# A vision tower with routed experts: results added onto the output by indirect DMAs, and the experts' weights split ahead, during attention

## The chip, the cores and the metric

One core of a Trainium2 chip runs the whole program in one launch. The metric is the device time of that launch in microseconds (us). Three runs of the kernel before took 516.57, 517.81 and 518.07 us; the median is 517.81.

## What is computed

32 images of 3 x 96 x 96 are cut into 36 patches each; with two class rows that makes 38 tokens of 256 numbers, 1216 tokens in all. Everything is float32.

```python
h = patches @ tok_W + b;  h = [cls_tok, class_token, h] + pos_emb      # 38 tokens per image
h = h + attention(layernorm(h))         # 16 heads of 64, causal within an image, then w_u, b_u
x = layernorm(h)
p = softmax(x @ W_router);  keep the 2 largest of 8, scaled to sum 1   # weights w[token, expert]
for e in range(8):
    y = (silu(x @ W_gate[e] + b_gate[e]) * (x @ W_up[e] + b_up[e])) @ W_out[e] + b_out[e]
    h = h + w[:, e] * y                 # only the 2 chosen experts have w != 0
```

## The kernel before

Every large matmul is made of three (hi x hi, hi x lo, lo x hi) of numbers in float32r. So each matrix is split: ScalarE copies it to float32r (the `h` tile: Wqh, Wgh, hTh), another engine subtracts that from the original (the `l` tile: Wql, Wgl, hTl).

**Attention.** The tokens are worked on in 4 groups of 8 images, each as three blocks of 114, 114 and 76 tokens (NS). `turn_steps` writes one order of steps for all engines; each engine's `turn(T, g)` walks through it and issues its own part of each step. FIRST embeds group 0. LOOP (three times, g = 0 to 2) does attention for group g and embeds group g+1. LAST does attention for group 3. In a turn there are 12 quarter-blocks of scores: at step t come S(t) (TensorE scores; VectorE row maximum L1369 and nmax L1373; ScalarE exponentials, "exp", L822), PT(t-2) (transposes L1006, copies L832), AV(t-3) (L1019; reciprocal and product on VectorE L1382, L1389), and beside them x(t-1) (patch transposes L918 on TensorE, copies L791 and L792 on ScalarE, subtractions L1335 and L1337 on VectorE), values v, OT, embedding (emb, embedded, ln1), projection (proj, projected, ln2) and the routing of the group before (choose 0 to 5, rank, place). choose 0 to 3 find the two experts of each token; choose 4 and 5, at steps 6 and 7, compute its two weights into wst; place computes the row of each token in its expert's region of the DRAM tensor Xs, and GpSimd writes the normalized rows there (L659). Matmul results rotate over five PSUM banks and transposes over three: `mm_free` and `tp_free` make TensorE wait until the use before of a bank has been taken.

**Start.** SP loads the images, three small class and bias rows, w_q and w_v; ScalarE issues the loads of tok_W, of the class and position rows (L755, L756), and then w_k and w_u (L757, L758). VectorE adds the position rows (L1329) before the first embedded block. SP also writes 3584 KB of zeros into Ys (L579).

**H** keeps all 12 blocks of the residual in SBUF until the end.

**Experts.** Each expert's rows are cut into blocks of 128; with this input there are 23 blocks, of 2 or 3 to each expert. VectorE computes the table of counts and first blocks (tab, L1441 to L1452), and each engine reads it into registers. For a block: SP loads xs (L608), TensorE transposes it (`rows`, L1123), ScalarE and VectorE make bTh and bTl, TensorE makes gate and up (L1140), VectorE gsum, usum and hid (L1489 to L1494), ScalarE the silu (L873), TensorE transposes hid (L1147), hTh (ScalarE L877) and hTl follow, and `outputs` (L1133) runs one block later, then add_bo (L1484), and ScalarE stores ysb to the block's rows of Ys (L882). There are two slots for an expert's gate and up weights. When an expert is done, ScalarE copies two parts of the weights of the expert after next to float32r (L860), VectorE the third (L1473), GpSimd subtracts all three (L676) and issues the load of 1.5 MB for the expert two further on (L493); ScalarE issues the biases (L501). The weights of experts 0 and 1 are split in the last attention turn ("split").

**End.** VectorE has computed, for each token, its two row numbers in Ys (posy_i, L1456 to L1467). GpSimd gathers the 12 blocks for the lower chosen expert and then the 12 for the higher one:

```python
wait_first(pool, s_yst, done * 16 + 17)     # L733: k = 0 after the experts before the last, k = 1 after all
pool.indirect_dma_start(out=gath[k][0:n, b, :], out_offset=None, in_=Ys, in_offset=...)      # L736
dve.scalar_tensor_tensor(out=H[..], in0=gath[..], scalar=wst[..], in1=H[..], op0=mult, op1=add)   # L1523
```

SP stores each block of H once both have been added.

## Time and profile before

| | |
|---|---|
| median of the runs | 517.81 us |
| the profiled execution | 519.46 us, its span 517.5 us |
| busy: TensorE, VectorE, ScalarE, GpSimd | 424.4, 278.2, 206.6, 168.1 us |
| mean granted TensorE clock | 0.928 |
| DMA | 45.15 MB, mean 87 GB/s |

The profile takes one execution. A view that lists the chain of waits follows the work that ended last backwards; the timeline lists instructions with the idle time before them and what ended it; windows give busy time in a stretch. Engines are PE (TensorE; PEld its weight loads), DVE (VectorE), ACT (ScalarE), POOL (GpSimd), SP; a q behind the name is the engine's queue of issues. L12 is line 12 of the kernel before. Buffer numbers are left out of names, and a name can be that of a tile that lies at the same place.

### The profile page before, as it was taken

The numbers are of one execution on the slowest core, as the hardware profiler recorded it, in microseconds if no ns is written. First come the engines' busy times: TensorE is split into PE (matmuls) and PEld (weight loads), VectorE is DVE, ScalarE is ACT, GpSimd is POOL, SyncE is SP. The second block draws the span as 40 slices with busy tenths as digits, with TensorE's granted clock in tenths as the row PEclk, the third lists the DMA queues.
The fourth block names the chain that finished last, engine by engine and source line by source line (L and its number), as shares of the span: only waits on it lengthen the run. The fifth ranks groups of instructions, "written<-read, shape, count | busy, mean of one in ns | idle before, by whom it ended". The sixth has DMA issues, their size and how long they took to land.

```text
span 517.5 us, 10147 instructions
## 1 busy us (share of the span) xinstructions
PE 424.4 (82%) x3032; PEld 371.5 (72%) x3032; DVE 278.2 (54%) x842; ACT 206.6 (40%) x534; POOL 168.1 (32%) x153
## 2 busy tenths in 40 slices
PE   1559999999999999999999998416999998999400
PEld 1458888997889988898988888315787876788300
DVE  3373374741565722666523664462677775777432
ACT  0427663435752436753435555201334442442100
POOL 3033022200051200042100447153067194552874
PEclk9979999999999999999999997756999998999855
DMA  7970021000110000010600120157354565332334
GB/s 198 361 279 8 6 84 31 4 2 2 59 56 4 0 1 1 1 49 8 236 1 1 35 87 11 28 159 262 99 172 126 188 193 189 96 82 64 93 97 119
DMA packets 29969, 45.15 MB, mean 87 GB/s; under 512 B 6016, under 2 KB 21025, under 8 KB 29790
## 3 DMA queue, kind: packets, MB, share of 16 engines
q1 hardware_dynamic: 13654, 19.20, 11.3%
q0 software_dynamic: 7824, 15.21, 9.8%
q10 hardware_dynamic: 8456, 10.36, 6.6%
q8 instruction: 12, 0.20, 0.1%
q14 instruction: 23, 0.19, 0.1%
HBM read 32.48 MB, written 12.22 MB: 86 GB/s over the span
## 4 chain that ended last, share of the span: by engine, by line
PE 60%; issue 13%; DMA 8%; POOL 7%; DVE 6%; ACT 3%; SPq 1%; ACTq 1%; POOLq 0%; DVEq 0%
PE bank L909 13%; PE bank L911 11%; PE bank L910 11%; PE bank L995 8%; PE bank L1019 5%; POOL raws L736 5%; DMA pos<-in_L_tok_pos_emb_dram 4%; PE bank L1006 3%; DMA xs<-Xs 3%; PE bank L1147 2%; PE bank L990 2%; DVE hid L1494 1%; PE bank L1031 1%; PE bank L918 1%; PE bank L1123 1%
## 5 line engine op out<-in xcount | busy, mean ns | idle before, releaser
L659 POOL DMA_INDIRECT Xs<-xn,pos_i x30 | 33.8, 1127 | 124.9 <-DVE pos_i L1283 117.3
L1369 DVE TENSOR_REDUCE rowmax<-bank 114x4 f32<-114x456 f32 (+1 forms) x48 | 27.6, 576 | 55.6 <-PE bank L995 53.6
L822 ACT ACTIVATE PP<-bank,nmax 114x114 f32<-114x114 f32 (+1 forms) x192 | 50.5, 356 | 7.8 <-DVE nmax L1373 7.4
L995 PE MATMUL bank<-KT,QT 64*114 64x114 f32 (+1 forms) x384 | 45.8, 259 | 0.0
L995 PEld LDWEIGHTS bank<-KT,QT 64*114 64x114 f32 (+1 forms) x384 | 37.8, 165 | 10.7 <-issue 10.7
L1019 PE MATMUL bank<-V,PP 114*114 114x65 f32 (+1 forms) x384 | 41.3, 251 | 0.2 <-ACT PP L832 0.2
L1019 PEld LDWEIGHTS bank<-V,PP 114*114 114x114 f32 (+1 forms) x384 | 38.8, 171 | 0.3 <-ACT PP L832 0.3
L676 POOL TENSOR_TENSOR Wgl<-raws,Wgh 128x1024 fp32r<-128x1024 f32 x8 | 19.2, 2394 | 58.2 <-ACT Wgh L860 53.6
L736 POOL DMA_INDIRECT raws<-Ys,posy_i x24 | 28.8, 1202 | 16.5 <-issue 16.5
L811 ACT ACTIVATE V<-bank 114x512 f32<-114x512 f32 (+1 forms) x24 | 14.3, 597 | 47.5 <-PE bank L911 47.5
L832 ACT ACTIVATE PP<-bank 114x456 f32<-114x456 f32 (+1 forms) x48 | 24.4, 509 | 20.0 <-PE bank L1006 19.8
L909 PE MATMUL bank<-Wuh,OTh 128*114 128x256 f32 (+1 forms) x96 | 29.1, 303 | 1.9 <-DVE OTl L1207 1.9
L909 PE MATMUL bank<-Woh,hTh 128*128 (+1 forms) x96 | 29.1, 303 | 1.5 <-DVE hTl L1498 1.5
L877 ACT ACTIVATE hTh<-bank 128x512 fp32r<-128x512 f32 x23 | 13.8, 599 | 39.5 <-PE bank L1147 39.5
L911 PE MATMUL bank<-Wuh,OTl 128*114 128x256 f32 (+1 forms) x96 | 28.5, 297 | 0.0
L910 PE MATMUL bank<-Wul,OTh 128*114 128x256 f32 (+1 forms) x96 | 28.5, 297 | 0.0
L686 POOL TENSOR_TENSOR rstd<-veps,minus_half 114x1 f32<-114x1 f32 (+1 forms) x12 | 7.6, 631 | 64.4 <-DVE veps L1305 64.4
L873 ACT ACTIVATE gact<-gsum 128x512 f32<-128x512 f32 x23 | 14.4, 627 | 33.4 <-DVE gsum L1489 33.4
L910 PE MATMUL bank<-Wol,hTh 128*128 (+1 forms) x96 | 27.2, 283 | 0.0
L911 PE MATMUL bank<-Woh,hTl 128*128 (+1 forms) x96 | 27.2, 283 | 0.0
L918 PE MATMUL bank<-ident,Xr 112*128 112x112 f32 x72 | 12.9, 301 | 15.4 <-DVE Xr L1295 9.5
L1006 PE MATMUL bank<-ident,PP 114*114 114x114 f32 (+1 forms) x192 | 25.3, 254 | 0.0
(201 smaller groups left out, 1264.0 us busy)
## 6 DMA issues: line engine op xcount, KB each, us to landing
Ys<-zero SPq DMA_DIRECT2D x1, 3584.0 KB, 20.6
X<-in_x_dram SPq DMA_DIRECT2D x24, 144.0 KB
raws<-in_L_ffn_W_gate_dram POOLq DMA_DIRECT2D x6, 512.0 KB, 4.4
raws<-in_L_ffn_W_up_dram POOLq DMA_DIRECT2D x6, 512.0 KB, 5.1
raws<-in_L_ffn_W_out_dram POOLq DMA_DIRECT2D x6, 512.0 KB, 6.5
Ys<-ysb ACTq DMA_DIRECT2D x24, 128.0 KB, 1.7
xs<-Xs SPq DMA_DIRECT2D x23, 128.0 KB, 2.1
bgu<-in_L_ffn_b_gate_dram ACTq DMA_DIRECT2D x6, 256.0 KB, 3.9
```

The lines of the kernel that those rows point to most:

```text
L659: pool.indirect_dma_start(out=Xs, out_offset=bass.IndirectOffsetOnAxis(ap=pos_i[0:NS[s], k, s:s + 1], axis=0), in_=xn2[0:NS[s], s, :], in_ ...
L676: pool.tensor_tensor(lo, raw[k][:, j * 1024:(j + 1) * 1024], hi.bitcast(F32), ALU.subtract).then_inc(s_wlo, 1)
L736: pool.indirect_dma_start(out=gath[k][0:n, b, :], out_offset=None, in_=Ys, in_offset=bass.IndirectOffsetOnAxis(ap=posy_i[0:n, b // NSUB, k ...
L822: ins = act.activation(Pr[0:n, r, h * n:(h + 1) * n], T.bank_of(("S", i))[0:n, h * n:(h + 1) * n], ACT.Exp, bias=nmax[0:n, r, h:h + 1], sc ...
L832: act.activation(PT[0:n, r, 0:4 * n], T.bank_of(use)[0:n, 0:4 * n], ACT.Copy).then_inc(s_tpact, 1)
L909: pe.matmul(dst, a_hi, b_hi, start=first, stop=False)
L910: pe.matmul(dst, a_hi, b_lo, start=False, stop=False)
L911: return pe.matmul(dst, a_lo, b_hi, start=False, stop=last)
L995: ins = pe.matmul(dst[0:n, h * n:(h + 1) * n], QT[r, half * 4 + h, t], KT[r, half * 4 + h, t], start=False, stop=(h == 3))
L1006: ins = pe.transpose(T.bank_of(use)[0:n, h * n:(h + 1) * n], Pr[0:n, r, h * n:(h + 1) * n], ident[0:n, 0:n])
L1019: ins = pe.matmul(T.bank_of(use)[0:n, h * (HD + 1):(h + 1) * (HD + 1)], PT[0:n, r, h * n:(h + 1) * n], V[0:n, s, (half * 4 + h) * 2 + par, :],
L1369: dve.tensor_reduce(rowmax[0:n, r, :], T.bank_of(use)[0:n, 0:4 * n].rearrange("p (h k) -> p h k", h=4), AX.X, ALU.max).then_inc(s_rm, 1)
```

## The change

- **Output.** Ys, the gathers, their products, wst, posy and the 12 final stores go. SP stores each block of H to the output as soon as it is projected; H is a ring of two groups. Each row of Xs gets 16 more columns: the token's 8 expert weights and its number. SP loads these for each block into iw behind xs. hid is multiplied by the row's weight, add_bo becomes bias x weight + y, and GpSimd adds each block's 128 rows onto the output by an indirect DMA, each after the one before has landed (an odd number of blocks gets one more, whose row numbers are all out of bounds).
- **Weights.** Experts 2 to 7 are split in the three LOOP turns: 12 pieces a turn (36 in all) of 128 x 512 numbers pass through three slots. SP loads a piece, ScalarE copies it to float32r, VectorE subtracts in place, SP stores both halves (512 KB) to the DRAM tensor WS. In the experts' stage there are three slots; ScalarE issues the loads of both halves (3 MB) for expert e+3 after expert e, SP those of expert 2 in the last turn and the biases.
- **Start.** SP issues all four attention weights, and the Ys zeros are gone. The order of the first steps is changed.
- **Routing.** choose 4 is moved to step 4 of a turn and writes the weights beside the rows; choose 5 is gone. hot and posf keep one turn only.

```diff
-                if t < 4:
+                if t < 5:
                     add("choose", t)
...
-                if t in (6, 7):
-                    add("choose", t - 2)
...
                 if t in split_at:
                     add("split", split_at.index(t))
+                if t < PIECES and following:
+                    add("piece", t)
...
-        first_steps += [("embedded", 0), ("ln1", 0), ("embedded", 1), ("ln1", 1), ("embedded", 2),
+        first_steps += [("embedded", 0), ("embedded", 1), ("ln1", 0), ("embedded", 2), ("ln1", 1),
                         ("xT", 0), ("ln1", 2), ("xT", 1), ("xT", 2)]
...
+        def store_piece(eng, n):
+
+            e, i = 2 + n // NPIECE, n % NPIECE
+            eng.wait_ge(s_plo, n + 1)
+            eng.dma_start(WS[e, :, :, i * PIECE:(i + 1) * PIECE].rearrange("a p n -> p a n"),
+                          pieces[:, n % RING].rearrange("p (a n) -> p a n", a=2)).then_inc(s_pst[n % RING], 16)
+
+        def load_weights(eng, e):
+            k = e % 3
+            for i, done in enumerate((s_wg[k], s_wp[k])):
+                eng.dma_start(Wgp[k][:, :, i * 1024:(i + 1) * 1024].bitcast(F32),
+                              WS[e, :, :, i * 1024:(i + 1) * 1024].rearrange("a p n -> p a n")).then_inc(done, 16)
+            eng.dma_start(Wo[:, e, :, :].bitcast(F32), WS[e, :, :, 2048:3072].rearrange("a p n -> p a n")).then_inc(s_wo[k], 16)
...
-            load_w(sp, 0)
-            load_w(sp, 2)
+            for n in range(4):
+                load_w(sp, n)
...
-            sp.dma_start(Ys.rearrange("(b p) e -> p b e", p=P),
...
+            def piece(g, t):
+                n = g * PIECES + t
+                store_piece(sp, n)
+                if n + RING < (GROUPS - 1) * PIECES:
+                    load_piece(sp, n + RING)
...
-                    sp.dma_start(xs[:], Xs[bass.ds(row, P), :]).then_inc(s_xs, 16)
+                    sp.dma_start(xs[:], Xs[bass.ds(row, P), 0:EMB]).then_inc(s_xs, 16)
+                    sp.wait_ge(s_iw, j * 16 + 16)
+                    sp.wait_ge(s_pads, 1)
+                    sp.dma_start(iw[:, bass.ds(j + 1, 1), :].rearrange("p a n -> p (a n)"),
+                                 Xs[bass.ds(row, P), EMB:ROW]).then_inc(s_iw, 16)
+                if e and e + 1 < EXPERTS:
+                    sp.wait_ge(s_us, at[e])
+                    load_bias(sp, e + 1, (e + 1) % 2)
...
+            def scatter_add(j, k, earlier):
+
+                wait_first(pool, s_iw, j * 16 + 32)
+                pool.tensor_copy(idx[k][:], iw[:, bass.ds(j + 1, 1), EXPERTS:EXPERTS + 1].rearrange("p a n -> p (a n)")
+                                 .bitcast(U32)).then_inc(s_idx, 1)
+                wait_first(pool, s_ysb, j + 2)
+                pool.tensor_copy(res[k][:], ring(j + 1)).then_inc(s_res, 1)
+                wait_first(pool, s_idx, j + 1)
+                wait_first(pool, s_res, j + 2 + NRING)
+                if earlier is not None:
+                    wait_first(pool, s_sct[1 - k], earlier)
+                pool.indirect_dma_start(out=outd, out_offset=bass.IndirectOffsetOnAxis(ap=idx[k][:, 0:1], axis=0),
+                                        in_=res[k][:], in_offset=None, bounds_check=TOKENS - 1, oob_is_err=False,
+                                        compute_op=ALU.add).then_inc(s_sct[k], 16)
...
+                    if kind == "piece":
+                        wait_first(act, s_pr[i % RING], g * (PIECES // RING * 16) + i // RING * 16 + 16)
+                        wait_first(act, s_pst[i % RING], g * (PIECES // RING * 16) + i // RING * 16 + 16)
+                        act.activation(his[i % RING].bitcast(F32R), los[i % RING], ACT.Copy
+                                       ).then_inc(s_phi, 1)
...
-                if e + 2 < EXPERTS:
-                    raw_there(act, e + 2)
-                    weights_hi(e + 2, 0)
-                    weights_hi(e + 2, 1)
-                    load_bias(act, e + 2, e % 2)
-            store_y(at[EXPERTS])
+                if e + 3 < EXPERTS:
+                    load_weights(act, e + 3)
...
+                    if kind == "piece":
+                        dve.wait_ge(s_phi, g * PIECES + i + 1)
+                        dve.tensor_tensor(los[i % RING].bitcast(F32R), los[i % RING], his[i % RING],
+                                          ALU.subtract).then_inc(s_plo, 1)
```

The part of scatter_add's results that VectorE makes: `add_bo(j, e)` is now `ysb[j % 4] = bo[e] * iw[j, e] + y`, and waits for s_res instead of the store of Ys; `hid = gact * iw[j + 1, e] * usum`.

## Rows read from the trace of the kernel before

**Rows 1.** The page: engine's busy time, granted clock by slices, a costly group.
```profile
PE 424.4 (82%) x3032; PEld 371.5 (72%) x3032; DVE 278.2 (54%) x842; ACT 206.6 (40%) x534; POOL 168.1 (32%) x153
...
PEclk9979999999999999999999997756999998999855
...
L676 POOL TENSOR_TENSOR Wgl<-raws,Wgh 128x1024 fp32r<-128x1024 f32 x8 | 19.2, 2394 | 58.2 <-ACT Wgh L860 53.6
```
**Rows 2.** Windows: length; busy us (instructions) of five engines; clock, DMA share, GB/s.
```profile
14.00:16.00 2.00, 0.00 (x0) 0.00 (x0) 0.00 (x0) 0.00 (x0) 0.00 (x0) 1.00 1.02 383
...
122.40:195.50 73.10, 71.48 (x582) 64.16 (x581) 37.83 (x143) 36.09 (x111) 12.23 (x15) 1.00 0.07 21
...
372.43:482.24 109.81, 104.12 (x600) 87.81 (x600) 77.49 (x127) 42.99 (x72) 59.87 (x35) 0.98 0.45 136
```
**Rows 3.** The chain of waits: start us, length us, what.
```profile
6.00 20.00 DMA pos<-in_L_tok_pos_emb_dram
...
349.94 2.12 DMA xs<-Xs
...
423.73 7.59 DMA xs<-Xs
...
475.31 1.21 POOL raws L736
...
510.04 3.81 DMA raws<-Ys,posy_i
```
**Rows 4.** Timeline of the start: start us, length us, engine, line, work [idle before].
```profile
7.22 5.42 ACTq L553 DMA_DIRECT2D KT<-in_L_attn_w_k_dram  x1
...
8.23 1.35 PE L918 MATMUL bank<-ident,Xr 112*128 112x112 f32 x6 [8.23 <-DVE Xr L1295]
...
16.26 0.32 ACT L791 ACTIVATE pTh<-bank 128x144 fp32r<-128x144 f32 x1 [14.17 <-issue]
...
26.02 0.42 DVE L1329 TENSOR_TENSOR pos<-pos 114x256 f32<-114x256 f32 x1 [3.98 <-DMA pos<-in_L_tok_pos_emb_dram]
...
28.93 1.22 DVE L1195 TENSOR_TENSOR Wql<-QT,Wqh 128x1024 fp32r<-128x1024 f32 x1
```
**Rows 5.** Waits from 0 to 60 us: total us, times, longest.
```profile
DVE xn L1355 <- POOL rstd L686: 1.5, 3, 0.7
```
**Rows 6.** Timeline of the second looped turn, VectorE and TensorE.
```profile
143.07 0.63 DVE L1369 TENSOR_REDUCE rowmax<-bank 114x4 f32<-114x456 f32 x1 [0.93 <-PE bank L995]
...
146.87 0.31 DVE L1335 TENSOR_TENSOR pTl<-bank,pTh 128x144 fp32r<-128x144 f32 x1 [0.31 <-DVE live L1291]
...
147.54 0.50 PE L918 MATMUL bank<-ident,Xr 112*128 112x112 f32 x3
...
150.53 0.17 DVE L1258 TENSOR_SCALAR sm<-sm 128x3 f32<-128x3 f32 x1 [0.15 <-DVE sm L1257]
...
161.42 0.47 DVE L1369 TENSOR_REDUCE rowmax<-bank 76x4 f32<-76x304 f32 x1 [3.93 <-PE bank L995]
```
**Rows 7.** The page's DMA issues: count, median us from issue to landing.
```profile
Xs<-xn,pos_i POOLq DMA_INDIRECT x30, 3.4
```
**Rows 8.** Timeline of ScalarE's copies to hTh, two of the 23.
```profile
426.14 0.60 ACT L877 ACTIVATE hTh<-bank 128x512 fp32r<-128x512 f32 x1 [2.05 <-PE bank L1147]
...
434.43 0.60 ACT L877 ACTIVATE hTh<-bank 128x512 fp32r<-128x512 f32 x1 [2.21 <-PE bank L1147]
```
**Rows 9.** Who waited for L1494; xs landing times; waits of TensorE, 404 to 436.
```profile
PE bank L1147: 3.9, 7
...
DMA to landing us min/median/max: 1.9/2.1/7.6
...
PE bank L1123 <- DMA xs<-Xs: 2.3, 1, 2.3
```
**Rows 10.** Timeline of VectorE at the end.
```profile
485.66 0.42 DVE L1484 TENSOR_TENSOR ysb<-bank,bo 128x256 f32<-128x256 f32 x1 [2.10 <-DMA Ys<-ysb]
...
513.87 0.48 DVE L1523 SCALAR_TENSOR_TENSOR H<-raws,wst,H 76x256 f32<-76x256 f32 x1 [0.55 <-DMA raws<-Ys,posy_i]
```

More of the change, by code:

```diff
@@ L134, in vit_tower @@
         X = a("X", [P, CHANNELS, HALF])
-        tok_W_raw = a("tok_W_raw", [P, CK * EMB])[:]
+        spare = ExitStack()
+        tok_W_raw = sb("tok_W_raw", [P, CK * EMB], F32, spare)[:]
+        spare.close()
+        pieces = a("pieces", [P, RING, 2 * PIECE])
+        his = [pieces[:, i, 0:PIECE] for i in range(RING)]
+        los = [pieces[:, i, PIECE:2 * PIECE] for i in range(RING)]
         pos = a("pos", [BM, EMB])
@@ L184, in vit_tower @@
         hTh, hTl = (sb(n, [P, MK * P], F32R) for n in ("hTh", "hTl"))
-        ysb = sb("ysb", [P, EMB])
-        ty = sb("ty", [P, GROUPS, 2, NSUB, EXPERTS])
+        ysb = sb("ysb", [P, NRING, EMB])
+        iw = sb("iw", [P, MAXBLOCKS + 2, ROW - EMB])
+        res = [sb(f"res{i}", [P, EMB]) for i in range(2)]
+        idx = [sb(f"idx{i}", [P, 1], U32) for i in range(2)]
         st8 = sb("st8", [P, EXPERTS, EXPERTS])
         nbc = sb("nbc", [P, EXPERTS, MAXNB])
-        gath = [r.rearrange("p (b e) -> p b e", e=EMB) for r in raw]
         bank = [ctx.enter_context(nc.psum_tensor(f"bank{i}", [P, 512], F32)) for i in range(8)]
@@ L216, in vit_tower @@
         s_xs = sem("s_xs")
-        s_yst = sem("s_yst")
-        s_gath = [[sem(f"s_gath{k}_{i}") for i in range(n)] for k, n in enumerate((GROUPS, BLOCKS))]
-        s_out = sem("s_out")
+        s_iw = sem("s_iw")
+        s_res = sem("s_res")
+        s_idx = sem("s_idx")
+        s_pads = sem("s_pads")
+        s_pairs = sem("s_pairs")
+        s_sct = [sem(f"s_sct{i}") for i in range(2)]
+        s_iota = sem("s_iota")
         s_set = sem("s_set")
@@ L592, in _ @@
                 load_bias(sp, e, e)
+            for done in s_pst:
+                sp.wait_ge(done, 16 + 16 * (GROUPS - 1) * PIECES // RING)
+            sp.wait_ge(s_wlo, 6)
+            load_weights(sp, 2)
+            for i in range(1, NSUB):
+                store_rows(LAST, GROUPS - 1, i)
             sp.wait_ge(s_mmdve, END["dve"])
@@ L728, in _ @@
[L728 to L739 removed]
+            pool.wait_ge(s_tab, 1)
@@ new lines, in ring @@
+            def ring(j):
+                return ysb[:, bass.ds(j % NRING, 1), :].rearrange("p a n -> p (a n)")
+            def scatter_add(j, k, earlier):
[11 more added lines that the diff above has]
+                                        compute_op=ALU.add).then_inc(s_sct[k], 16)
@@ L1230, in step @@
                         wait_first(dve, s_ro, done[0])
-                h = [hot[:, bass.ds(turn, 1), k].rearrange("p a s e -> p (a s) e") for k in range(2)]
+                h = [hot[:, k] for k in range(2)]
                 if part == 0:
@@ L1256, in choose @@
                 if part == 4:
-                    step(dve.tensor_tensor(sm[:], tpr[:, :, 0], tpr[:, :, 1], ALU.add))
-                    step(dve.tensor_scalar(sm[:], sm[:], 1e-8, None, ALU.add))
+                    step(dve.scalar_tensor_tensor(out=sm[:], in0=tpr[:, :, 0], scalar=1e-8, in1=tpr[:, :, 1],
+                                                  op0=ALU.add, op1=ALU.add))
                     step(dve.reciprocal(ri[:], sm[:]))
-                    step(dve.tensor_tensor(pw[:], pr[:], bc3(ri[:]), ALU.mult))
-                if part == 5:
-                    for k in range(2):
-                        step(dve.tensor_tensor(tmp8[:], h[k], pw[:], ALU.mult))
-                        step(dve.tensor_reduce(wst[:, bass.ds(turn, 1), k].rearrange("p a s -> p (a s)"),
-                                               tmp8[:], AX.X, ALU.add))
+                    step(dve.tensor_tensor(weights, pr[:], bc3(ri[:]), ALU.mult), False)
+                    step(dve.tensor_copy(row_ids, idu[:]), False)
+                    step(dve.tensor_scalar(idu[:], idu[:], live_ids[:, 0:1], None, ALU.add))
             def place(turn, src, final=False):
@@ L1291, in place @@
                 step(dve.memset(live[:], 1.0))
+                step(dve.memset(live_ids[:], float(GT)))
             def reorder(c):
@@ L1426, in _ @@
             turn(LAST, GROUPS - 1)
-            for part in range(4):
+            for part in range(5):
                 choose(GROUPS, part)
@@ L1493, in hidden @@
                 dve.wait_ge(s_silu, j + 1)
-                dve.tensor_tensor(hid[:], gact[:], usum[:], ALU.mult).then_inc(s_hid, 1)
+                dve.scalar_tensor_tensor(out=hid[:], in0=gact[:],
+                                         scalar=iw[:, bass.ds(j + 1, 1), e:e + 1].rearrange("p a n -> p (a n)"),
+                                         in1=usum[:], op0=ALU.mult, op1=ALU.mult).then_inc(s_hid, 1)
             def hidden_lo(j):
```

282 lines of the change are left out of this document (144 added, 138 removed).

## The prediction

> **What bounds the kernel now.** I read the page first: TensorE is busy for 424.4 us of a span of 517.5, and its granted clock stands at 9 tenths in most slices but falls in the first, around the stage border and in the last [rows 1]. So some stretches are TensorE's and some are not, and I cut the span by the windows view [rows 2]: a looped attention turn takes 73.1 us with TensorE busy for 71.5, so the turns are its own; in the experts' stage it is busy 104.1 of 109.8 us. The chain of waits names what sets the two ends: a DMA for the position rows, 20 us long, that lands at 26.0, and from 475.31 one indirect gather after the other, the last issued at 510.04 and 3.81 in landing [rows 3]. The profiled execution took 519.46 us, 1.96 more than its span; the median of the runs is 517.81, 1.65 lower. I sum against the span and add the 0.3 between them at the end.
>
> **The start.** ScalarE issues w_k and w_u itself. The first issue alone holds its queue for 5.42 us, and its first copy of transposed patches starts only at 16.26, after 14.17 us of waiting, though the first transposes began at 8.23 [rows 4]. With the loads on SP this copy can start near 10. But the add of the position rows, which every embedded row needs, stands until 26.02 for its own DMA [rows 4]. Moved weights do not shorten that: it shared its engines with two megabytes of SP's, now with three or four, but no longer with the zeros for Ys. I take it to land 1 us earlier; the bounds are 2 us later (another megabyte in its way) and 6.5 earlier (if it comes as much sooner as ScalarE is free). The new order of the first embedded and ln1 steps puts one block's work over the power on GpSimd, for which VectorE now stands 1.5 us in three waits [rows 5]; 1 us of it goes. Start: -2 (between +1 and -7).
> 20 us is long for so small a DMA. The Trainium skill (DMA: Bandwidth & Descriptors, on why a DMA increments its semaphore by 16) says that the count of engines is the largest number up to 16 that divides the slowest dimension, and 37 rows would make one. By that rule the start gives the -2, as SP's queue on that engine is no shorter than before; without it -7.
>
> **The three looped turns.** Twelve pieces a turn are added, at the ends of steps 0 to 11: a ScalarE copy of 512 columns, then, waiting for it, a VectorE subtraction of 512 columns. The first is 0.6 us (the copies to hTh are of that size [rows 8]), the second half of the 1.22 of 1024 columns [rows 4], 0.61. SP's store and next load of a piece have three steps, some 12 us, to land; no price. H becomes a ring of six blocks, whose stores wait for work that is past; no price.
> TensorE has 1.6 us of gaps in a turn, so all that it waits for is added. VectorE seems free over a turn, but in steps 2 to 8 it works through small dependent operations, 0.17 us each and 0.15 of waiting between them, and its one wait for TensorE there is 0.93 us at 143.07; the next is 3.93 at 161.42 [rows 6]. The tie is a bank. TensorE starts the transposes of patch column 5 at 147.54, just after VectorE has taken column 4 (from 146.87, two subtractions): slack 0.1 us [rows 6]. Before that point VectorE now gets pieces 1 to 4, 2.4 us; a wait for ScalarE's copy in step 2, about 0.4; the routing weights, moved forward from step 6, about 1.1 (three waits of 0.32 and two cheap ones); and one more memset in the placing, 0.3. That is 4.2, less 0.93 and 0.1, so 3.2 us of TensorE standing. Pieces 5 to 8 are 2.4 more, but the routing weights of steps 6 and 7 (eight dependent operations at 0.32, 2.6 us) are gone from there. Steps 9 to 11 come after the 3.93 us of slack and carry layer norms, and three pieces of 0.61 there give about 0.8 more. 4 us a turn, 12 in all. Bounds: 0, if the banks give more slack than I see, and 7 a turn, 21 in all, if every subtraction shows (12 x 0.61). The last turn has no pieces: nothing.
>
> **The stage border.** TensorE waits there for the first load of rows, issued at 349.94 [rows 3], after SP has read its table registers. VectorE's work on Ys positions lies beside that; it goes, and is worth nothing. The small iw loads (16 columns) stand behind each xs load; no price.
>
> **The experts' stage.** From the hTh copy of block 2 (372.43) to that of block 22 (482.24) are 20 intervals, 109.8 us [rows 2]. TensorE is busy for 104.1 of them. The rest, 5.7, is waiting: for hid 3.9 over the whole stage, for xs 2.3 at one place, where hTh at 434.43 follows that at 426.14 by 8.3 us, while a usual block is 5.1 [rows 8, 9]. At 5.07 a block the 20 would take 101.4, so up to 8.4 us are to be had. All splitting leaves the stage: GpSimd's subtractions of 2.4 us [rows 1], ScalarE's and VectorE's copies. What they did to hid goes with them; GpSimd's small copies (res, idx) remain to meet it. hid becomes a scalar_tensor_tensor, which for 256 columns is 0.48 against 0.42 for the simple add [rows 10]: 0.06, inside its slack.
> What comes back: each expert's load grows from 1.5 to 3 MB. An xs load of 2.1 us median took 7.59 behind 1.5 MB and the biases, and TensorE stood 2.3 for it [rows 3, 9], so it has some 5 us. At the 383 GB/s of the best stretch [rows 2] 3 MB take 8 us, over one or two xs loads. Five such loads at 0.5 us each: 2.4 back (bounds: none, and 5 x 3.2 = 16). Stage: -6 (between -8.4 and +8).
>
> **The tail.** Now 24 gathers, 1.5 us apart, run from 475.31 to 511, 29 us beyond the last hTh, with products and stores after them [rows 3]. They go. In their place: the last outputs are there by 485.66, the time of the last add [rows 10]; add_bo 0.48; GpSimd's copy 0.6 (a quarter of the 2.39 for 1024 columns [rows 1]); one accumulating scatter; then an empty one, as 23 blocks are odd. No row has an accumulating DMA. From below it costs a plain scatter, 3.4 from issue to landing [rows 7]; from above that and a read of the rows, for which the fastest xs load took 1.9 [rows 9], 5.3. I take 4.4, the middle. End: 485.7 + 0.5 + 0.6 + 0.7 for the scatter before it, still under way, + 4.4 + 3.4 for the empty one = 495.3, so -22. Weight loads delay scatters too, and each waits for the one before it; I give 2 back: -20 (between -24 and 0).
> The scatters are a chain of their own. From the first ysb near 367 (a block before 372.43), 24 x 4.4 = 106 us end at 473, before TensorE; with 4 us more at each of five loads, at 493, just there. The ring of four in ysb lets VectorE run ahead.
>
> **Sum.** 517.5 - 2 + 12 - 6 - 20 = 501.5, and 0.3: 502 us.
>
> **The rivals.** (a) The pieces hide, TensorE stands no longer in the turns. For it: it is the engine that bounds them by 71.5 of 73.1. Against it: 0.1 us of slack at 147.54. 502 - 10 = 492. (b) The chain of accumulating scatters sets the end. It is longer than TensorE's blocks from 5.07 us each. The kernel is slower than before when the chain exceeds 517.5 + 1.6 - 10 (start and turns) - 367 = 142 us, 5.9 for each of 24. At 6.6 the end is 367 + 10 + 158 = 535. For it: 7.59 us for a load in a full queue [rows 3], and each scatter waits for its predecessor; against it: 3.4 for a plain one [rows 7]. The Trainium skill (DMA: Bandwidth & Descriptors, Two DMAs through the same engine are not ordered) has only the completion semaphore as order between such DMAs, so this wait belongs to the method; no run here shows its price. (c) The 3 MB loads starve xs: 3.2 us at each of five, less the 2.4 already in, and some at a second block: 502 + 11 = 513. One of the loads before did it, the others did not. (d) The pieces show in full, 21 for 12: 511. (e) The position rows land 6.5 us earlier: 497. For it: the weights behind them in the same queue are gone; against it: those stood behind, not ahead. (f) The change does not do what it says, if GpSimd reaches its scatters only after the blocks: then as (b).
>
> **How the numbers follow.** Forecast 0.42, (a) 0.18, (b) with (f) 0.13, (c) 0.10, (d) 0.10, (e) 0.07. The forecast's own range is 497 to 508. For 8 in 10 I go down to 490, below rival a, and up to 518, over c and d; b stays outside. From no change this kernel's measurement tells 0.3%, 1.6 us. Faster: all but b and a fifth of c and d, 0.83; same 0.04; slower 0.13.
>
> **What would show it.** Turns of 77 us, with TensorE waiting on pTl, bear out the attention step; 73 refute it. hTh 5.07 apart across the borders of experts bear out that step; TensorE waiting for xs speaks for (c). The last scatter issued just behind the last add bears out the tail; GpSimd waiting through the whole stage for its own previous DMA speaks for (b), and above 5.9 us for one the whole prediction is wrong. The position add before 22 us speaks for (e).

## The result and the profile after

The changed kernel takes 536.5 us (median of four runs, 532.8 to 537.6) against 517.7 for the kernel before on the same chip: 1.036 times as long, 95% interval 1.032 to 1.039. The forecast was 502 us, with 490 to 518 as its range; it was wrong in direction and outside its range. The profiled execution has a span of 535.5 us, 18.0 more than before.

The page of the changed kernel (busy time, and issues with their size and median us to landing) stands against [rows 1, 7]:

```profile
PE 442.1 (83%) x3032; PEld 383.5 (72%) x3032; DVE 280.4 (52%) x831; ACT 216.6 (40%) x558; POOL 138.1 (26%) x168
...
out_dram<-res,idx POOLq DMA_INDIRECT x24, 4.1
```

TensorE is busy for 17.7 us more with the same 3032 matmuls. More busy time for the same instructions is not more work; it is a lower clock, and the windows say where. Length, busy time of five engines, clock, DMA share and GB/s of the three looped turns, of 2 us slices within the second, and of the experts' stage from the first hTh to that of block 22:

```profile
50.65:130.33 79.68, 74.95 (x581) 66.71 (x580) 44.65 (x153) 42.82 (x123) 13.08 (x15) 0.96 0.44 143
130.33:211.36 81.03, 76.37 (x582) 67.91 (x581) 44.55 (x153) 42.70 (x123) 13.14 (x15) 0.94 0.43 140
211.36:290.81 79.45, 74.81 (x582) 66.54 (x581) 44.61 (x153) 42.80 (x123) 13.21 (x15) 0.96 0.49 161
...
158.00:160.00 2.00, 1.94 (x15) 1.97 (x15) 1.97 (x5) 1.02 (x3) 1.70 (x2) 0.70 0.91 272
160.00:162.00 2.00, 2.00 (x10) 1.60 (x11) 1.37 (x6) 1.39 (x5) 1.69 (x2) 0.50 0.93 327
...
164.00:166.00 2.00, 2.00 (x11) 1.42 (x10) 0.00 (x0) 0.59 (x1) 1.14 (x1) 0.59 1.00 302
...
190.00:192.00 2.00, 2.00 (x12) 2.00 (x11) 1.75 (x6) 0.00 (x0) 0.73 (x1) 0.50 0.00 0
...
382.68:517.45 134.77, 121.17 (x660) 100.32 (x660) 80.24 (x133) 35.44 (x66) 47.45 (x63) 0.95 0.62 180
```

The second turn is 7.9 us longer than before [rows 2]: TensorE stands 3.0 us longer and is 4.9 us longer at its work. Its main waits in that turn (total us, times, longest):

```profile
PE bank L1008 <- DVE pTl L1429: 1.6, 1, 1.6
PE bank L999 <- DVE OTl L1297: 1.0, 1, 1.0
```

And the two on pTl in its timeline, with the one on OTl:

```profile
148.95 0.60 PE L1096 MATMUL bank<-ident,PP 114*114 114x114 f32 x4 [0.67 <-DVE pTl L1429]
158.06 0.48 PE L1008 MATMUL bank<-ident,Xr 112*128 112x112 f32 x3 [1.60 <-DVE pTl L1429]
...
189.38 0.45 PE L999 MATMUL bank<-Wuh,OTh 128*114 128x256 f32 x1 [1.03 <-DVE OTl L1297]
```

TensorE stands for 1.60 us until 158.06. Within 0.8 us of that the granted clock goes from 1.00 to 0.50, from the level of 2.4 to that of 1.2 GHz, and stays there until 165.6, for 6.8 us. The first and the third turn have the same stall, of 1.7 and 1.6 us, and behind it the same fall for 6.8 us. The second turn has one fall more, of 3.4 us, behind the wait for OTl that ends at 189.38; the other two turns have that wait too, and the clock stays at 1.00 behind it.

In the experts' stage TensorE waits for xs five times, and four times the clock falls behind the wait or in its last microsecond. First a load in the chain of waits:

```profile
396.64 7.11 DMA xs<-Xs
```

Then the wait for it in the timeline, between ScalarE's copies to hTh of the two blocks beside it:

```profile
398.61 0.60 ACT L977 ACTIVATE hTh<-bank 128x512 fp32r<-128x512 f32 x1 [1.76 <-PE bank L1238]
...
403.80 0.44 PE L1213 MATMUL bank<-ident,xs 128*128 128x128 f32 x2 [2.31 <-DMA xs<-Xs]
...
407.48 0.60 ACT L977 ACTIVATE hTh<-bank 128x512 fp32r<-128x512 f32 x1 [2.83 <-PE bank L1238]
```

The windows behind it:

```profile
403.00:405.00 2.00, 1.20 (x8) 1.15 (x9) 0.45 (x2) 0.38 (x1) 1.22 (x2) 0.89 1.03 399
405.00:407.00 2.00, 2.00 (x11) 2.00 (x11) 0.12 (x1) 0.00 (x0) 0.54 (x2) 0.50 0.71 180
407.00:409.00 2.00, 2.00 (x10) 1.68 (x9) 1.17 (x2) 0.60 (x1) 0.40 (x1) 0.75 0.00 0
```

And the stage's total of such waits:

```profile
PE bank L1213 <- DMA xs<-Xs: 12.7, 5, 3.4
```

Behind the fourth of the five there is no fall; the wait and the window from its last half us on:

```profile
463.54 0.44 PE L1213 MATMUL bank<-ident,xs 128*128 128x128 f32 x2 [2.39 <-DMA xs<-Xs]
```
```profile
463.00:468.00 5.00, 4.46 (x28) 4.01 (x29) 2.23 (x4) 0.98 (x2) 2.17 (x3) 1.00 0.82 218
```

In the case from 398.61 on there are 8.9 us between two blocks in place of 5.3. A load of 7.11 us leaves TensorE 2.31 us without xs, and the clocks of 0.89, 0.50 and 0.75 in the three windows come to 3.4 us at half clock. Only in the tail did the change bring what it should. The last ysb, and the last two scatters (the second is the empty one) against 510.04 and the products behind it [rows 3, 10]:

```profile
520.92 0.48 DVE L1562 SCALAR_TENSOR_TENSOR ysb<-bo,iw,bank 128x256 f32 x1 [2.15 <-PE bank L1001]
524.08 1.57 POOL L829 DMA_INDIRECT out_dram<-res,idx  x1 [1.99 <-DMA out_dram<-res,idx]
527.84 1.57 POOL L829 DMA_INDIRECT out_dram<-res,idx  x1 [1.66 <-DMA out_dram<-res,idx]
```

| stretch | before | after | difference | forecast |
|---|---|---|---|---|
| start, to the first scores | 49.35 | 50.65 | +1.3 | -2 |
| three looped turns | 219.1 | 240.2 | +21.1 | +12 |
| last turn and border, to hTh of block 0 | 93.2 | 91.9 | -1.3 | 0 |
| experts, hTh of block 0 to 22 | 120.6 | 134.8 | +14.2 | -6 |
| from there to the end | 35.3 | 18.1 | -17.2 | -20 |

### The profile page after: what moved, and what is told of

It reads as the page before. It is cut to its first block, busy times and chain, and to the rows that moved or that the text cites. A ratio compares the mean times of both kernels' runs of the same rounds, so it can differ in the third digit from the quotient of the medians.

```text
span 535.5 us, 10661 instructions
## 1 busy us (share of the span) xinstructions
PE 442.1 (83%) x3032; PEld 383.5 (72%) x3032; DVE 280.4 (52%) x831; ACT 216.6 (40%) x558; POOL 138.1 (26%) x168
## 4 chain that ended last, share of the span: by engine, by line
PE 53%; issue 13%; DMA 13%; DVE 12%; ACT 3%; POOL 2%; SPq 1%; ACTq 1%; DVEq 1%; POOLq 0%
PE bank L999 12%; PE bank L1000 10%; PE bank L1001 10%; DMA xs<-Xs 7%; PE bank L1085 7%; DMA pos<-in_L_tok_pos_emb_dram 4%; PE bank L1109 4%; PE bank L1096 2%; PE bank L1238 2%; PE bank L1080 1%; DVE usum L1573 1%; DVE hid L1576 1%; DMA out_dram<-res,idx 1%; PE bank L1213 1%; DVE rowmax L1463 1%
## 5 line engine op out<-in xcount | busy, mean ns | idle before, releaser
L761 POOL DMA_INDIRECT Xs<-xn,pos_i x30 | 35.9, 1198 | 133.3 <-DVE pos_i L1370 125.7
L829 POOL DMA_INDIRECT out_dram<-res,idx x24 | 37.7, 1570 | 49.0 <-DMA out_dram<-res,idx 34.0
L1085 PE MATMUL bank<-KT,QT 64*114 64x114 f32 (+1 forms) x384 | 48.3, 268 | 0.0
L999 PE MATMUL bank<-Wgp,bTh 128*128 128x512 f32 x92 | 40.3, 438 | 1.0 <-DVE bTl L1554 1.0
L1000 PE MATMUL bank<-Wgp,bTh 128*128 128x512 f32 x92 | 37.9, 412 | 0.0
L1001 PE MATMUL bank<-Wgp,bTl 128*128 128x512 f32 x92 | 37.6, 409 | 0.0
L1406 DVE TENSOR_TENSOR pieces<-pieces 128x512 fp32r<-128x512 f32 x36 | 25.4, 705 | 17.4 <-ACT pieces L889 17.4
L1213 PE MATMUL bank<-ident,xs 128*128 128x128 f32 x48 | 10.2, 297 | 26.2 <-DMA xs<-Xs 26.2
L999 PE MATMUL bank<-Wo,hTh 128*128 (+1 forms) x96 | 30.4, 317 | 1.5 <-DVE hTl L1582 1.5
L1213 PEld LDWEIGHTS bank<-ident,xs 128*128 128x128 f32 x48 | 6.6, 148 | 31.0 <-DMA xs<-Xs 28.4
L1000 PE MATMUL bank<-Wo,hTh 128*128 (+1 forms) x96 | 28.4, 296 | 0.0
L1001 PE MATMUL bank<-Wo,hTl 128*128 (+1 forms) x96 | 28.3, 294 | 0.0
```

The lines of the kernel that those rows point to most:

```text
L761: pool.indirect_dma_start(out=Xs, out_offset=bass.IndirectOffsetOnAxis(ap=pos_i[0:NS[s], k, s:s + 1], axis=0), in_=xn2[0:NS[s], s, :], in_ ...
L829: pool.indirect_dma_start(out=outd, out_offset=bass.IndirectOffsetOnAxis(ap=idx[k][:, 0:1], axis=0), in_=res[k][:], in_offset=None, bounds ...
L999: pe.matmul(dst, a_hi, b_hi, start=first, stop=False)
L1000: pe.matmul(dst, a_hi, b_lo, start=False, stop=False)
L1001: return pe.matmul(dst, a_lo, b_hi, start=False, stop=last)
L1085: ins = pe.matmul(dst[0:n, h * n:(h + 1) * n], QT[r, half * 4 + h, t], KT[r, half * 4 + h, t], start=False, stop=(h == 3))
```

## The experiments

All are edits of the changed kernel unless said otherwise. Ratios are to the kernel before.

**e1: no pieces.** The step "piece" is not added, and the pieces' DMAs go. In e1 and e2 all experts' weights are loaded from one slot of WS, so the loads stay and the experts' results are wrong.

```diff
-                if t < PIECES and following:
-                    add("piece", t)
```

> The changed kernel without its 36 pieces: no loads and stores of pieces, no copies of ScalarE, no subtractions of VectorE. All experts' weights are loaded from one slot of WS, which is written once at the start, so the experts' results are wrong and their loads are the same 3 MB. Theory A (the pieces are all that the turns lost, their stalls and the lower clock that follows them): each looped turn is back at 73.1 us with a granted clock of 1.00, and the kernel at 536.5 - 21 = 515.5 us. Rival B (a part comes from the rest of the change in a turn, routing weights moved to step 4, the stores of H): turns stay above 75 us, and the kernel above 520.

516.2 us, ratio 0.995 (0.992 to 0.998). **e2: only VectorE's subtraction is left out**; ScalarE's copies and the DMAs stay.

```diff
-                        dve.tensor_tensor(los[i % RING].bitcast(F32R), los[i % RING], his[i % RING],
-                                          ALU.subtract).then_inc(s_plo, 1)
+                        dve.sem_inc(s_plo, 1)
```

> Pieces with their DMAs and ScalarE's copies, only VectorE's subtraction left out (the experts' weights come from one slot of WS as in e1; the results of the experts are wrong). Theory A, VectorE: the turns are within 0.7 us of those without pieces, the wait of TensorE for pTl is below 0.3 us, the clock 1.00, the kernel at 516. Rival C, ScalarE's copies of 0.6 us delay exponentials and hi halves: half of the 7 us a turn stays, the kernel at 525. Rival D, the DMAs of the pieces are in the way: all of it stays, 536.

519.8 us, ratio 1.005 (1.003 to 1.008). The second turn of e1, then that of e2:

```profile
123.67:196.79 73.12, 71.47 (x582) 64.16 (x581) 36.97 (x141) 35.92 (x111) 12.30 (x15) 1.00 0.08 25
```
```profile
125.75:200.21 74.46, 71.70 (x582) 64.16 (x581) 37.02 (x141) 42.45 (x123) 12.29 (x15) 1.00 0.47 152
```

Without pieces a turn is the 73.1 us of before: nothing else of the change costs a turn anything. With copies and 150 GB/s of DMA it is 74.5, clock 1.00. So 1.4 us are ScalarE's and the DMAs' part, and VectorE's subtraction brings 5.1 to 6.6, clock included. Its own busy time is 7.6 (44.65 against 37.09 in the first turn).

**e5: the subtraction on GpSimd** (and, in the start, the load of 37 position rows as 36 and 1).

```diff
-                        dve.tensor_tensor(los[i % RING].bitcast(F32R), los[i % RING], his[i % RING],
+                        pool.tensor_tensor(los[i % RING].bitcast(F32R), los[i % RING], his[i % RING],
...
-                act.dma_start(pos[i * TOK + 1:(i + 1) * TOK, :], tok_pos[0]).then_inc(s_pos, 16)
+                act.dma_start(pos[i * TOK + 1:(i + 1) * TOK - 1, :], tok_pos[0, 0:TOK - 2]).then_inc(s_pos, 16)
+                act.dma_start(pos[(i + 1) * TOK - 1:(i + 1) * TOK, :], tok_pos[0, TOK - 2:TOK - 1]).then_inc(s_pos, 16)
```

> Two edits that meet in no stretch: GpSimd does the subtractions of the pieces in place of VectorE, and each load of the 37 position rows is cut in two, 36 rows and 1 row. Nothing is left out. Turns: with VectorE's subtraction left out (e2) they took 74.5 us at a granted clock of 1.00. Theory A, VectorE's time is what stalls TensorE: 74.5 to 75.5 us a turn and a clock of 1.00, though GpSimd needs 1.2 us for a piece; the kernel at 536 - 17 = 519. Rival: GpSimd's 14 us a turn slow VectorE or hold up its rstd, xn and bias work, and the turns stay above 77. Start: by the Trainium skill's rule on the count of engines 36 rows go to 12 engines in place of one, and the position rows land before 15 us in place of 27.5; the first scores are then at 50.7 - 5 = 45 or, if q and k wait for the weights anyway, at 49. Without that rule they land at 27 as before.

513.2 us, ratio 0.990 (0.987 to 0.992): 1% less than before. The windows of two of its turns:

```profile
42.78:117.54 74.76, 71.67 (x581) 64.20 (x581) 41.16 (x141) 42.67 (x123) 27.72 (x27) 1.00 0.47 153
117.54:193.67 76.13, 73.12 (x581) 65.64 (x580) 40.68 (x141) 42.66 (x123) 27.60 (x27) 0.98 0.46 149
```

The add of the position rows in its timeline:

```profile
18.76 0.42 DVE L1422 TENSOR_TENSOR pos<-pos 114x256 f32<-114x256 f32 x1
```

The turns are those of e2 to 0.2 us, with 15 us more of GpSimd in each; VectorE was the wrong engine, not the pieces the wrong idea. (The second of its three turns is 1.4 us longer: behind a wait of 1.04 us for OTl, which the others have too, the clock falls to 0.50 for 3.4 us.) And the start is 7.9 us shorter than that of the changed kernel: first scores at 42.78. The position add stood at 27.57 and now at 18.76, where it waits for no DMA. The Trainium skill (DMA: Bandwidth & Descriptors, Why a DMA increments its semaphore by 16 and not by 1) takes, for the number of DMA engines, the largest divisor up to 16 of the row count, 1 for 37 and 12 for 36. The times agree with it (27.57, and 18.76 without a wait); no trace here shows the engines.

**e12: the kernel before with that same cut of the position rows**, and nothing else.

> The kernel before, with the loads of the position rows cut in 36 rows and 1 row and nothing else changed. Position rows that land at 15 in place of 26 move the first embedded block, the first scores come at 49.4 - 7 = 42 us, and the kernel is 7 us faster, 511. If w_k and w_u, which ScalarE issues here behind them, hold the start (its first copy comes only at 16.26), the gain is smaller: scores at 46, 514.

513.9 us, ratio 0.993 (0.989 to 0.997), 0.7% less than before; first scores at 46.40, so 3.0 earlier, not 7. In its chain of waits stands another DMA:

```profile
7.48 12.72 DMA QT<-in_L_attn_w_q_dram
```

The rows were the start's bound by 3 us only; behind them comes w_q. The other 4.9 us came only in the changed kernel, where ScalarE issues no weights; that this is why was not tried alone.

**e6: pieces at the steps where VectorE has idle time** (0, 1, 2, 8 to 11 and 14 to 18), still with its subtractions.

```diff
-                if t < PIECES and following:
+                if t in PIECE_AT and following:
```

> The 12 pieces of a turn at the steps 0, 1, 2, 8 to 11 and 14 to 18, where VectorE has idle time, in place of 0 to 11; nothing else. Theory A (VectorE's chain of small operations in steps 3 to 7 has no room, its other steps have): turns of 74.5 us as in e2, clock 1.00, the kernel at 519. Rival: the pieces cost as much in steps 9 to 18 through the layer norms and xT, and the turns stay above 77.

544.6 us, ratio 1.050 (1.046 to 1.054): the theory fell. From the timeline of the second turn's end:

```profile
202.94 0.69 DVE L1407 TENSOR_TENSOR pieces<-pieces 128x512 fp32r<-128x512 f32 x1 [3.72 <-ACT pieces L890]
...
206.26 0.35 PE L1030 MATMUL bank<-ident,xn 76*128 76x76 f32 x2 [2.66 <-DVE xn L1507]
```

The window behind it:

```profile
206.80:210.90 4.10, 2.49 (x13) 2.04 (x13) 0.76 (x2) 1.17 (x3) 0.00 (x0) 0.59 0.87 304
```

The stalls of the middle of the turn are smaller (0.65 and 0.51), but the steps at the end are short, a slot's store and next load do not seem to be done in three of them, and VectorE stands 3.72 us for a piece in front of the layer norm that the next turn's first matmuls need. TensorE waits 2.66 and its clock falls, 81.8 us a turn. Idle time of an engine is no slack if what is put there can wait for a DMA.

**e3: no weights loaded in the experts' stage** (experts 3 to 7 use the slots as they are).

```diff
                 if e + 3 < EXPERTS:
-                    load_weights(act, e + 3)
+                    for done in (s_wg, s_wp, s_wo):
+                        act.sem_inc(done[e % 3], 16)
```

> The changed kernel in which ScalarE issues no weights in the experts' stage: experts 3 to 7 use the slots of experts 0 to 2 as they are (their results are wrong). Theory: the 3 MB loads starve xs, and the stalls of TensorE let its clock fall; without them no xs load is above 4 us, all blocks are 5.3 apart, from hTh of block 0 to block 22 117 us instead of 134.8, the kernel at 519. Rival: accumulating scatters or the 16-column loads hold up xs; then xs loads of 7 us stay and the kernel is above 530.

519.5 us, ratio 1.002 (0.999 to 1.005). The window of the stage:

```profile
384.36:501.21 116.85, 115.77 (x660) 95.35 (x660) 79.65 (x132) 35.53 (x66) 46.14 (x63) 1.00 0.40 73
```

The view of the tile xs:

```profile
DMA to landing us min/median/max: 2.0/2.7/3.6
```

All 22 intervals are 5.3 us and the clock is 1.00: 17.9 us of the stage are the loads' doing, of which 12.7 are waits for xs and most of the rest is the clock (TensorE busy 5.4 less).

**e4: xs loaded two blocks further ahead**, into a ring of two, from which ScalarE copies it.

```diff
-                    sp.wait_ge(s_bT, j + 1)
-                    sp.dma_start(xs[:], Xs[bass.ds(row, P), 0:EMB]).then_inc(s_xs, 16)
+                    wait_first(sp, s_cp, j + 1)
+                    wait_first(sp, s_xs, j * 16 + 16)
+                    sp.dma_start(xr_slot(j), Xs[bass.ds(row, P), 0:EMB]).then_inc(s_xs, 16)
```

> The changed kernel with xs loaded into a ring of two, two blocks further ahead, from which ScalarE copies each block to xs (0.4 us). Nothing is left out. If TensorE's loss in the experts' stage is its wait for xs alone, the 7 us loads stay and are hidden, and the stage is 118 us: kernel at 520, as in e3 within 2 us. If the loads also cost through biases, iw, scatters or the ports, it stays above 525 while e3 goes to 519.

535.6 us, ratio 1.034 (1.029 to 1.038): the kernel is no faster. Yet the window of the stage is:

```profile
384.86:506.45 121.59, 117.07 (x660) 96.70 (x660) 79.72 (x133) 42.31 (x88) 40.08 (x56) 0.99 0.66 196
```

Its last ysb and its last scatter but the empty one:

```profile
509.93 0.48 DVE L1583 SCALAR_TENSOR_TENSOR ysb<-bo,iw,bank 128x256 f32 x1 [2.15 <-PE bank L1022]
...
524.05 1.57 POOL L840 DMA_INDIRECT out_dram<-res,idx  x1 [2.53 <-DMA out_dram<-res,idx]
```

The stage is 13.2 us shorter, and that scatter still goes out at 524: 14 us behind the last ysb, where it was 3.2. GpSimd's waits for the scatter before grow from 34.0 to 59.7 us, those for ysb fall from 52.8 to 19.9. The scatters had been a second chain at nearly the pace of the blocks, hidden by the stalls. This is rival b of the prediction, and it sits behind the starved loads.

**e7: the 3 MB in two bursts of 1.5 MB.**

```diff
+                one(at[e])
+                if 0 < e and e + 2 < EXPERTS:
+                    load_weights(act, e + 2, 1)
+                with act.Fori(at[e] + 1, at[e + 1]) as j:
+                    one(j)
                 if e + 3 < EXPERTS:
-                    load_weights(act, e + 3)
+                    load_weights(act, e + 3, 0)
```

> The 3 MB of an expert are issued in two bursts of 1.5 MB: half behind expert e, half behind the first block of expert e + 1. Nothing is left out. If an xs load waits for the bytes that stand in front of it, 1.5 MB are 4 us: xs loads of 4 to 5 us, just inside the 5 us that a block leaves it, TensorE's waits for xs below 1 us each, no fall of the clock, hTh of block 0 to 22 in 120 us in place of 134.8, the kernel at 522. If only the sum of the bytes counts, there are ten loads of 5 us and the stage stays above 130.

537.8 us, ratio 1.040 (1.034 to 1.045). The stage takes 127.0, waits for xs 9.8 us in six places, longest load 7.7; less, not away. Its last ysb is at 513.05 and its last real scatter, one before the empty one of 528.16, at 524.30: again the chain.

**e8: e4, e5's start, e6 and e7 together**, and the scatters as one and then pairs.

> Pieces at VectorE's idle steps (e6), weights in bursts of 1.5 MB (e7), xs two blocks ahead (e4), position rows cut 36 + 1 (e5), and the scatters as one and then pairs, so that 23 blocks need no empty one. Nothing is left out. If the gains add: start -2 to -5, turns -17, experts -15, tail -4 (the empty scatter), so 536 - 40 = 496, and the chain of scatters has no backlog at the end (last one issued within 2 us of the last ysb). If the scatters keep a backlog as in e4, up to 15 us more, 511.

533.8 us, ratio 1.028 (1.023 to 1.033). It contains e6's slow turns (81.9), so its total says little; but its stage takes 118.4, its last ysb is at 507.40 and its last scatter at 526.36. 23 scatters in 134 us, 6.1 each.

**e9 and e10: the chain.** e9 is e8 with e5's pieces in place of e6's. e10 adds one thing: a scatter waits for the one before it only at the first block of an expert.

```diff
+                    first = pool.value_load(firsts16[0:1, bass.ds(j, 1)], min_val=0, max_val=16)
+                    wait_first(pool, s_sct[k], own)
...
-                if earlier is not None:
-                    wait_first(pool, s_sct[1 - k], earlier)
+                    wait_first(pool, s_sct[1 - k], other + first)
```

> GpSimd's subtractions and the cut position rows (e5), xs two blocks ahead (e4), bursts of 1.5 MB (e7), no empty scatter. Nothing is left out. Theory B: the chain of scatters, each behind the one before, now sets the end. In e8 it took 148.5 us from the first hTh to the end, 6.1 us a scatter; with that stage's start at 361.5 as in e5 the kernel takes 511, hardly less than e5 (513), though TensorE's blocks are done at 480. Theory T (TensorE's blocks set the end, e8 was late for another reason): 361.5 + 118.5 + 14.5 + 1.5 = 496.

> As e9, but a scatter waits for the one before it only where its block is the first of an expert (rows of one expert's blocks are of different tokens); otherwise only for the one before that, whose buffer it takes. Nothing is left out. Theory B (the wait for the predecessor is what the chain costs): two scatters are under way at once, the chain is faster than the blocks, the last scatter goes out within 3 us of the last ysb, and the kernel takes 361.5 + 118.5 + 14.5 + 1.5 = 496. Rival: the scatters are slow because the loads take the engines' bandwidth, whatever they wait for: above 505.

e9: 513.3 us, ratio 0.990 (0.983 to 0.996), as e5, though its stage takes 118.8 in place of e5's 132.7. e10: 498.0, ratio 0.963 (0.957 to 0.970). GpSimd's waits in front of its scatters, of e9 and then of e10:

```profile
POOL out_dram L853 <- DMA out_dram<-res,idx: 75.6, 20, 8.0
```
```profile
POOL out_dram L865 <- DMA out_dram<-res,idx: 22.6, 8, 4.9
```

The last ysb and the last scatter in the timeline of e9, and in that of e10:

```profile
484.76 0.48 DVE L1597 SCALAR_TENSOR_TENSOR ysb<-bo,iw,bank 128x256 f32 x1 [2.14 <-PE bank L1040]
...
503.35 1.57 POOL L853 DMA_INDIRECT out_dram<-res,idx  x1 [2.46 <-DMA out_dram<-res,idx]
```
```profile
481.93 0.48 DVE L1624 SCALAR_TENSOR_TENSOR ysb<-bo,iw,bank 128x256 f32 x1 [2.15 <-PE bank L1056]
...
484.15 1.56 POOL L865 DMA_INDIRECT out_dram<-res,idx  x1 [1.05 <-DMA out_dram<-res,idx]
```

18.6 us of backlog became 2.2, and the kernel 15.3 us faster. Theory B stands: one scatter of e10 takes longer to land, 5.2 us by the median against 4.1, but two are under way at once. The waits for the predecessor were the chain's price, and it, not TensorE, set the end once xs was there. e10 leaves nothing out and beats both kernels.

**e11: hid in two halves**, on e10.

> As e10, and hid is made in two halves of 256 columns, so that its first transposes start half an instruction earlier. Nothing is left out. Theory: the clean block of 5.30 us in place of 5.07 is TensorE's wait for hid, whose scalar_tensor_tensor of 512 columns takes 0.75; half of it hidden takes this wait away: 5.1 us a block, 22 x 0.2 = 4.4 us less than e10. Rival: the 0.2 us comes from elsewhere (GpSimd's copies beside VectorE's gsum and usum), then the blocks stay at 5.3 and the time as e10.

499.0 us, ratio 0.964 (0.958 to 0.970), so no gain; blocks of 5.4. VectorE in one block of it:

```profile
408.40 0.69 DVE L1636 TENSOR_TENSOR usum<-bank,bgu 128x512 f32<-128x512 f32 x1 [0.71 <-PE bank L1056]
409.26 0.88 DVE L1641 SCALAR_TENSOR_TENSOR hid<-gact,iw,usum 128x256 f32<-128x256 f32 x2 [0.16 <-DVE usum L1636]
410.06 0.41 DVE L1617 TENSOR_TENSOR bTl<-bank,bTh 128x256 fp32r<-128x256 f32 x1
```

The transposes do start earlier, but two halves take 0.88 in place of 0.75, bTl stands behind them, and the next gate matmul needs bTl. **e13: hid as a tensor_tensor again**, on e10, without the weight.

```diff
-                dve.scalar_tensor_tensor(out=hid[:], in0=gact[:],
-                                         scalar=iw[:, bass.ds(j + 1, 1), e:e + 1].rearrange("p a n -> p (a n)"),
-                                         in1=usum[:], op0=ALU.mult, op1=ALU.mult).then_inc(s_hid, 1)
+                dve.tensor_tensor(hid[:], gact[:], usum[:], ALU.mult).then_inc(s_hid, 1)
```

> As e10, with hid = gact * usum as a tensor_tensor again, without the row's weight, so the output is not scaled by it; all else stands. In the traces VectorE's hid starts 0.16 us behind usum as scalar_tensor_tensor and 0.03 behind it as tensor_tensor, and takes 0.75 in place of 0.69. Theory: these 0.2 us are the whole of the longer block, since TensorE reaches the transposes of hid just when hid is done: blocks of 5.07 to 5.1 us, stage 118 - 4.8 = 113, kernel at 493. Rival: the longer block is due to GpSimd's copies and indirect DMAs beside VectorE, or to the matmuls themselves: blocks stay above 5.2.

493.4 us, ratio 0.954 (0.951 to 0.957), as forecast; undisturbed blocks are 5.10 apart (402.74, 407.86, 413.00, 418.12). VectorE in the changed kernel, and in e13:

```profile
515.10 0.69 DVE L1573 TENSOR_TENSOR usum<-bank,bgu 128x512 f32<-128x512 f32 x1 [0.67 <-PE bank L1001]
515.96 0.75 DVE L1576 SCALAR_TENSOR_TENSOR hid<-gact,iw,usum 128x512 f32<-128x512 f32 x1 [0.16 <-DVE usum L1573]
```
```profile
405.69 0.69 DVE L1635 TENSOR_TENSOR usum<-bank,bgu 128x512 f32<-128x512 f32 x1 [0.70 <-PE bank L1056]
406.41 0.69 DVE L1638 TENSOR_TENSOR hid<-gact,usum 128x512 f32<-128x512 f32 x1
```

The instruction is 0.06 longer, as costed, and it begins 0.17 behind usum's end in place of 0.03. Together 0.20, and the block is longer by 0.20. In the stage as a whole e13 saved only 0.4 us in its profiled execution (117.64 against 118.07), as one xs came 3.0 us late there. The medians of e10 and e13 are 4.6 us apart, but e10's four runs spread from 493.7 to 501.0 and the two intervals touch: the 0.20 rests on the spacing of the blocks, not on the totals. The output of e13 lacks the weights, so it is no version to keep; a place for the weight off this path would be worth some 4.4 us, an estimate from 22 blocks.

The edit takes two things away at once, the scalar operand and the work on registers that finds block j's column of iw. The view of the line of hid in the changed kernel shows that work, once for each hid (ns min/median/max); e13's line of hid has none:

```profile
L1576 DVEq FUSED_REGOPS  x23: 72/75/83, 381.0 to 515.8; - x23
```

Which of the two makes the later start is not shown.

**e14: scatters that do not add**, on e3, timed once (516.8 us).

> As e3 (no weights loaded in the experts' stage), with the scatters onto the output not accumulating, so that rows are overwritten. It gives the price of the addition: in e3 an accumulating scatter takes 4.2 us from issue to landing by the median, a plain one of 128 rows to Xs took 3.4 in the kernel before. Theory: reading the rows costs about 0.8, so 3.4 here. Rival: the price is in the queue and the writes of 128 rows to the output, and it stays at 4.2.

The last real scatter in the timeline of e3, then of e14, and the landing times in the view of the output tile, of e3 and of e14:

```profile
507.87 1.57 POOL L829 DMA_INDIRECT out_dram<-res,idx  x1 [2.01 <-DMA out_dram<-res,idx]
```
```profile
504.75 0.98 POOL L829 DMA_INDIRECT out_dram<-res,idx  x1 [1.04 <-issue]
```
```profile
DMA to landing us min/median/max: 2.8/4.2/4.7
```
```profile
DMA to landing us min/median/max: 2.1/2.4/3.7
```

4.2 by the median for an accumulating scatter (e3, weights not loaded), 2.4 for a plain one: the addition costs 1.8 us, 0.6 of it already on GpSimd. Both expectations missed it; the plain scatter to Xs [rows 7], 3.4 with six of them queued at a time, was a poor stand-in for a single one.

## Why the prediction was wrong, step by step

The steps sum to -16 us as forecast and to +18 as measured. 20 of the 34 between them lie in the experts, 9 in the turns.

- **Start, -2: failed, +1.3.** The position rows landed later (add at 27.57 for 26.02) in place of 1 us earlier, and the start as a whole came out just past its bound of +1. Rival e's size was right: e5 moves the add by 8.8 us and the first scores by 7.9. But its cause is the shape of the load, and the change does not touch it. The Trainium skill's rule on divisors, weighed beside the sum, had named that cause.
- **The looped turns, +12: mechanism right, a term missing.** Stalls of 4 us a turn were forecast, 3.0 came (4.7 of waits against 1.7), at pTl and the bank tie named. What the sum lacked is that TensorE then works on at 1.2 GHz for a stretch: 3.3 to 4.9 us a turn, more than the stall itself (4.9 where a second fall follows). With it the turns land at the upper bound of 21. The rows for it were at hand: the clock of before stands at 5 to 7 tenths just around the stage border, where TensorE waits [rows 1]. Rival d has the right number, 21, and another reason: that every subtraction shows. They do not; e2 and e5 put them at 5.1 to 6.6 a turn.
- **Last turn and border, 0:** -1.3; small, and not taken apart.
- **Experts, -6: failed, +14.2, past the bound of +8.** Three terms. The borders' 8.4 was there: no block is long for splitting any more. (It was more than the 5.7 us of waits beside it; the rest was busy time.) The loads, +2.4, were the mis-sized term: 17.9 in e3's comparison. I had the mechanism (rival c, 16 as the bound) but took five stalls of 0.5, since "it has some 5 us"; an xs load took 7.1 to 8.2 beside 3 MB, and the block gives it about 5, so 2.3 to 3.4 are left each time, and the half clock behind four of the five was not in the 2.4. The 3.2 of the bound had it in without a name, as it came from a whole block of 8.3 us less 5.07; five of them make 16, near the 17.9. And hid, "0.06, inside its slack", was 0.20 on the path of each of 22 blocks, 4.4 us (e13). The timeline of before shows no slack there: hid follows usum at once and its transposes follow hid.
- **Tail, -20: right in kind, -17.2.** 4.4 for an accumulating scatter against 4.1 measured; the last one goes out 3.2 behind the last ysb, not 1.8.
- **Rival b, 0.13:** not what made this kernel slower; in the changed kernel 23 scatters go out 6.1 us apart (389.36 to 524.08), which is the pace of TensorE's blocks with their stalls (134.8 over 22). But it bounds every repair of the experts' stage. The 24 x 4.4 = 106 us of the prediction left out what the loads do to a chain that never pauses: in e9 six scatters come 8.1 to 10.1 us behind the one before, and only the last three, with all weights loaded, 4.6 to 4.7. That is 6.1 each on average in e8 and e9 too, where the blocks are at 5.4, and past the 5.9 that I had named as the point where it decides.
- **Two rivals' sums** do not follow from their own terms: (a) takes off 10 where the term is 12, and (c) adds 11 where 16 less 2.4 is 13.6. Neither moves the forecast.
- **What I said would show it:** turns of 77 with waits on pTl (79.4 to 81, waits on pTl) and waits for xs for rival c (12.7 us) were the right places to look. "The position add before 22" was not met.

The Trainium skill (DMA: Bandwidth & Descriptors, Queues, rings and completion order) has each DMA engine take turns between its queues, a whole packet of descriptors at a time. By that xs would share, not stand behind all 3 MB; xs loads of 7.1 to 8.2 us are about the 8 us that 3 MB need at 383 GB/s [rows 2], and with bursts of 1.5 MB (e7) the longest is still 7.7. No run here shows the packets, so how xs loses its turns stays open.

## What to carry to other kernels

Price a stall of the bounding engine twice: the wait, and what the granted clock may do behind it, read from a place in the same profile where that engine already waits. Before a stall is mended, look for the second chain that kept pace with it (here scatters and blocks, both 6.1 us apart), and ask of each of its waits whether two neighbours can truly conflict. Work moved off its engine should go to the one whose queue nothing urgent stands behind, and "has slack" must be read from the end of that very instruction to the start of its reader.

## What the hardware showed that I had not expected

- A stall of 1.6 to 1.7 us is followed by a fall of the granted clock to 0.50 for 6.8 us in each of the three turns; at stalls of 0.4 to 0.7 (e2) it stays at 1.00 in all three. In between it can go either way: behind the wait of 1.0 us for OTl it fell in one turn of three in the changed kernel and in one of three in e5. And of five waits for xs one, of 2.39 us, had no fall behind it.
- A load of 37 rows took 20 to 21 us; as 36 rows and 1 row it is no longer waited for at 18.8.
- An accumulating scatter of 128 rows takes 4.2 us where a plain one takes 2.4, and GpSimd is busy 1.57 with it in place of 0.97.
- A scalar_tensor_tensor whose scalar is a column of iw, found by registers, starts 0.17 us behind the end of the instruction ahead of it on VectorE, a tensor_tensor without it in the same place 0.03.
- With 15 us of subtractions a turn on GpSimd (e5), VectorE is busy for 41.2 us with the work that took it 37.1 in e2, yet the turn grows by 0.2 only.
